# Third tile of a group: the gated product moved in among the statistics, a set of transposes moved ahead of the value products, and GpSimd's operations held by extra waits

**Trace summary.** How to read it: one execution, slowest core, us unless ns; L and a number is a source line. 1 busy time by engine, 2 the same in 40 slices (tenths; PEclk the granted TensorE clock), 3 DMA queues, 4 the chain that set the end, 5 groups by cost and what they waited for, 6 DMA issues and landing times.

```text
span 906.2 us, 17098 instructions
## 1 busy us (share of the span) xinstructions
PE 834.1 (92%) x6557; PEld 597.0 (66%) x6557; DVE 723.9 (80%) x2056; ACT 614.5 (68%) x1183; POOL 112.0 (12%) x100
## 2 busy tenths in 40 slices
PE   3577999999999999999999999999999999999974
PEld 2554666677667766777667766776677666766563
DVE  3336888898889888888889889888888888887963
ACT  2464767868686777868687777867677677767542
POOL 1010000111211111111201111111201111101012
PEclk9788999999999999999999999999999999999988
DMA  9100000000000000000000000000000000000000
GB/s 265 39 24 22 1 24 2 22 2 13 24 13 23 13 24 1 18 19 14 23 13 23 13 24 1 13 24 13 23 14 23 13 24 1 13 23 13 1 13 24
DMA packets 18738, 20.29 MB, mean 22 GB/s; under 512 B 1888, under 2 KB 13024, under 8 KB 18528
## 3 DMA queue, kind: packets, MB, share of 16 engines
q1 hardware_dynamic: 17936, 19.17, 6.7%
q10 hardware_dynamic: 720, 0.02, 0.0%
HBM read 6.86 MB, written 4.19 MB: 12 GB/s over the span
## 4 chain that ended last, share of the span: by engine, by line
PE 55%; DVE 30%; ACT 11%; issue 2%; DMA 1%; POOL 1%; SPq 0%; POOLq 0%; DVEq 0%
PE ps L404 13%; PE ps L353 10%; PE ps L380 5%; DVE P L708 4%; ACT t L503 4%; ACT P_hi L495 4%; PE ps L291 4%; DVE m_half L645 4%; PE ps L363 3%; PE ps L365 3%; PE ps L364 3%; PE ps L284 3%; DVE shift_rows L654 3%; DVE d_half L664 2%; PE ps L386 2%
## 5 line engine op out<-in xcount | busy, mean ns | idle before, releaser
L404 PE MATMUL ps<-fold_vo,U 128*128 128x128 f32 x2048 | 243.9, 278 | 8.8 <-DVE tanh_r L691 6.6
L404 PEld LDWEIGHTS ps<-fold_vo,U 128*128 128x128 f32 x2048 | 240.3, 194 | 16.0 <-issue 10.2
L495 ACT ACTIVATE P_hi<-P 128x1024 f16<-128x1024 f32 x64 | 67.7, 1058 | 181.8 <-DVE P L708 181.8
L503 ACT ACTIVATE t<-ps 128x512 f32<-128x512 f32 x256 | 143.7, 603 | 10.3 <-PE ps L365 3.1
L523 ACT ACTIVATE U<-ps 128x512 f32<-128x512 f32 x256 | 131.7, 603 | 17.1 <-PE ps L386 17.1
L645 DVE TRANSPOSE_TENSOR_REDUCE m_half<-ps 128x16 f32<-128x512 f32 x128 | 89.6, 710 | 53.4 <-PE ps L353 46.7
L353 PE MATMUL ps<-t,zT 128*32 128x512 f32 x1024 | 123.9, 602 | 1.4 <-ACT ps L516 1.4
L719 DVE TENSOR_TENSOR P_lo<-P,P_hi 128x1024 f16<-128x1024 f32 x64 | 78.1, 1220 | 39.7 <-ACT P_hi L495 39.7
L363 PE MATMUL ps<-zT_hi,fold_qk_lo 128*128 128x512 f32 x256 | 101.8, 398 | 0.0
L365 PE MATMUL ps<-zT_hi,fold_qk_hi 128*128 128x512 f32 x256 | 101.3, 396 | 0.0
L364 PE MATMUL ps<-zT_lo,fold_qk_hi 128*128 128x512 f32 x256 | 100.8, 394 | 0.0
(11 more groups left out here) (90 smaller groups left out, 1206.0 us busy)
## 6 DMA issues: line engine op xcount, KB each, us to landing
z_own<-z_parts SPq DMA_DIRECT2D x16, 256.0 KB, 2.4
out_dram<-x SPq DMA_DIRECT2D x16, 256.0 KB, 2.3
z_prev<-z_parts SPq DMA_DIRECT2D x16, 192.0 KB, 2.5
t<-in_L_attn_W_qkv_dram SPq DMA_DIRECT2D x1, 1536.0 KB, 8.5
z_prev<-z_parts SPq DMA_DIRECT2D x16, 48.0 KB, 2.1
x<-in_L_attn_x_dram SPq DMA_DIRECT2D x2, 256.0 KB, 6.2
t<-in_L_attn_W_out_dram SPq DMA_DIRECT2D x1, 512.0 KB, 10.2
cst<-in_constants_dram SPq DMA_DIRECT2D x1, 344.0 KB, 5.1
```

What stands on the lines that cost most here:

```text
L404: op = mm(work(q, "out")[:, 0:128], U[:, h, :, :].rearrange("p b q -> p (b q)"), fold_vo[:, h, :], start=(h == 0), stop=(h == HEADS - 1))
L495: act.activation(P_hi[:, :, :], P[q % 2][:, :, :], ACT.Copy).then_inc(s_phi, 1)
L503: act.activation(t[(s + ahead) % 2][:, h, :], prod(j), ACT.Copy).then_inc(s_tev, 1)
```

**Starting point.**

| what | value |
|---|---|
| time, median of 3 runs | 908.45 us |
| profiled execution, its time and its span | 908.0 us, 906.2 us |
| TensorE matmul (PE) busy | 834.1 us, 92% |
| VectorE (DVE) busy | 723.9 us, 80% |
| ScalarE (ACT) busy | 614.5 us, 68% |
| GpSimd (POOL) busy | 112.0 us, 12% |
| chain that ended last, by engine | PE 55%, DVE 30%, ACT 11% |
| line 404, PE idle before it, of it released by tanh_r (line 691) | 8.8 us, 6.6 us |
| line 380 with z_own, PE idle before it, of it released by t (line 503) | 10.8 us, 10.4 us |
| mean granted TensorE clock | 0.978 |

**Reference program.**

```python
x = x + 0.5 * ffn(layernorm(x))
x = x + attn(layernorm(x))
x = x + 0.5 * ffn(layernorm(x))

def ffn(x):                       # x_prev is x shifted by one token, zero in front
    xr = mu_r * x + (1 - mu_r) * x_prev
    xk = mu_k * x + (1 - mu_k) * x_prev
    return sigmoid(xr @ W_r.T) * (square(relu(xk @ W_k.T)) @ W_v.T)

def attn(x):                      # 16 heads of 64, blocks of 32 tokens
    xn = rms_norm(x) * gamma
    q, k, v = split(xn @ W_qkv)
    p = softmax(mask(q @ k.T / 8))    # keys: the own block and the one before
    return (p @ v * sigmoid(xn @ W_gates + b_gates)) @ W_out
```

**Change tried.** On VectorE the gated product of the second feed-forward (line 691, `gated(1, "v2", ...)`) moves from the start of the third tile to the second tile, behind the softmax sums and ahead of what is left of the statistics. On TensorE the transposes T1 move from behind the value products and the gates to ahead of the value products, right after the transposes zT; T1 and G change places in the list of banks, and ScalarE's copy of T1 moves with it. On GpSimd four waits are added: the first square waits for the factor rows of the last tile, the second square for the shift rows of the second tile, the second addition for the statistics, and the second difference for the gates. The work itself is the same.

```diff
-        (2, "F"), (2, "out"), (2, "zT"), (2, "G"), (2, "T1"),
+        (2, "F"), (2, "out"), (2, "zT"), (2, "T1"), (2, "G"),
...
                     if q == 2 and not late and group(s + 2):
                         turn(2, "zT", z, s_zTp, g + 3, s_z, s_zT)
+                    if q == 2 and not late and group(s + 3):
+                        turn(2, "T1", y[0], s_yTp[0], g + 4, s_y[0], s_yT[0])
                     if q == 2 and late and group(s + 2):
                         gates(2)
-                    if q == 2 and late and group(s + 3):
-                        turn(2, "T1", y[0], s_yTp[0], g + 4, s_y[0], s_yT[0])
...
                         act.activation(zT[cur][:, WINDOW:], work(2, "zT"), ACT.Copy).then_inc(s_zT, 1)
+                    if q == 2 and group(s + 3):
+                        turned(2, "T1", 0, g + 3)
...
-                    if q == 2 and group(s + 3):
-                        turned(2, "T1", 0, g + 3)
...
-                    if q == 2 and group(s - 2):
-                        gated(1, "v2", 1, g - 2)
...
                         for _ in sums(q):
                             next(beside, None)
+                    if q == 1 and group(s - 2):
+                        gated(1, "v2", 1, g - 2)
                     together(beside)
...
                 if group(s + 2):
+                    if scored(s - 1, 3):
+                        pool.wait_ge(s_frows, QUADS * g + 1)
                     square(0, g + 2)
                 if group(s - 2):
                     difference(1, g - 2)
                 if group(s + 2):
                     add(0, g + 2)
                 if group(s - 2):
+                    if scored(s, 0):
+                        pool.wait_ge(s_shiftrows, QUADS * g + 3)
                     square(1, g - 2)
+                    if group(s - 1) or group(s + 2) or group(s + 3):
+                        pool.wait_ge(s_stat, g + 1 - FIRST)
                     add(1, g - 2)
                 if group(s + 3):
+                    if group(s + 2):
+                        pool.wait_ge(s_g, g + 3)
                     difference(0, g + 3)
```

**Outcome.** About level: a run takes 0.48% less time than it did.

The changed kernel takes 903.98 us (median of 6 runs, 903.31 to 905.21) against 908.48 us before (median of 6 runs, 908.43 to 908.83): a ratio of 0.9952, 95% interval 0.9939 to 0.9965. That is faster by 4.5 us, where 10 us were forecast and 903.0 us was the upper end of the range.

A forecast was written before the change was run, and what follows sets the result against it. TensorE was taken to bound the middle of the run; about 0.75 us in 11 slots and about 0.4 us in five made 10 us, giving 898.5 us, range 895.5 to 903.0 us.

The forecast's parts named there:

- The step that failed: Start and end of the run, outside the middle groups: claimed to change by little, with no size given.
- A second term: Five slots with only one of the two parts: claimed to save about 0.4 us each.
- the prediction's own argument that an earlier product buys little: Projection: its 0.45 us wait goes, but TensorE then waits 0.45 us longer at line 380 for ScalarE's copies of t.
- The sum for the full slots: The 11 slots in the middle that have both parts: claimed to save about 0.75 us each.
- the prediction's 0.56 and 0.26 us: Value products: T1 fills TensorE's hole, saving some 0.56 us; GpSimd's waits bring P and the copies about 0.26 us earlier.
- the factor rows of the fourth tile: VectorE: 1.52 us, 0.69 us undisturbed; claimed to buy nothing, as they lie before an idle stretch.

**Why the prediction was wrong.**

**The main cause of the shortfall is in the last slots, and it is the change's own doing.** The slots of the changed kernel won 8.6 us and its end gave 4.7 us back. In each slot the gated product was moved from behind the statistics to ahead of what is left of them once the softmax sums are through. After the last group there are no sums, so "what is left" is all of the statistics, and the product has to wait for values that TensorE starts to make only 3.3 us after the last addition. The last group's statistics start 5.22 us after that addition instead of 0.33 us, and the rest of the program hangs on them: from the addition to the last operation it is 21.22 us instead of 16.52. With the product put back behind the statistics in these slots alone, the kernel took 901.39 us against 909.99 us before in the same comparison, 8.6 us faster; with that order brought into the last slots of the kernel before and nothing else, it took 914.75 us, 4.8 us slower.

**The step that failed** was the sentence that the end and the start change by little; no row stood behind it. For the end it was wrong by 4.7 us. The sum was made for slots that have sums, statistics and a gated product, and the slot behind the last group has only the last two. The trace of before shows that order: the gated product at 890.28 us stands behind the statistics, which began at 886.00 us, and its values come out of TensorE's operations that start at 889.01 us.

**A second term was too high.** Five slots with one of the two parts were put at 0.4 us each, 2.0 us. The first two, with T1 alone, won 0.95 us together. Slots 13 and 14 of 0 to 15, with the gated product alone, lost 0.68 us (0.26 and 0.42), and without its move they are as long as before. The last, slot 15, won 0.20 us up to its last tile, as did the kernel before with only its last slots changed, so that is not the change's. Half a microsecond came of the 2.0. For the slots with the product alone the 0.4 us also went against the prediction's own argument that an earlier product buys little.

**The sum for the full slots was right.** Forecast were 0.75 us a group in 11 slots; a group went from 51.27 to 50.53 us, 0.74 us. The agreement is closer than the terms: the prediction's 0.56 and 0.26 us add to 0.82, and it does not say why it took 0.75. The parts are seen in the third tile on TensorE, from the factors (line 398) to the value products (line 380) and from there to the next scores (line 353):
- T1 ahead of the value products fills TensorE's wait for ScalarE's copies. Some 0.56 us were forecast, 0.48 us came: from line 380 to line 353 it is 2.88 us before and 2.40 us in every kernel with T1 moved. With T1 moved alone no wait is left ahead of the value products, a group takes 50.79 us, and the whole kernel 902.9 us, 7.1 us faster.
- GpSimd's waits were put at 0.26 us by way of VectorE's small operation of line 649, which now takes 0.17 us instead of 0.44. Without them a group is 50.79 us, with them 50.54. From line 398 to line 380 it is 8.79 us before and with T1 alone, and 8.54 us with the waits. The other operation that they free, the factor rows of the fourth tile (1.52 to 0.69 us), was to buy nothing, as it lies before an idle stretch of VectorE; that stretch grew from 1.26 to 2.08 us.
- The gated product's earlier start was said to buy little by itself, since TensorE would only wait later. With the other two parts in and the product at its old place in every slot a group takes 50.54 us and 8.54 us from line 398 to line 380, and with the new place 50.52 and 8.53. The wait at the projection that the profile before showed (0.45 us) was real, but the value products behind it were held by another chain, from P through ScalarE, and took up what was won ahead of them. So this part of the change is worth nothing that can be told from zero in the full slots; it costs 0.7 us in slots 13 and 14 and 4.7 us at the end.

**The clock is not the main cause.** The mean granted clock fell from 0.978 to 0.971 in the profiled executions, which invites the story that a denser kernel is throttled. With the gated product at its old place and all else changed, all four runs had 0.974, as five of the six of the changed kernel, and took 8.0 us off the kernel before, which had 0.974 to 0.978 beside them. So that clock is no reason for the missing time. In the two profiled executions about half of the fall lies in the first 110 us (0.89 before, 0.86 after), where the changed kernel is not behind. The windows of the changed kernel's end show the rest (columns: stretch, us, busy time of PE, PEld, DVE, ACT and POOL with their instructions, granted clock, DMA share, GB/s):

```profile
875.00:877.00 2.00, 2.00 (x12) 2.00 (x11) 0.00 (x0) 0.00 (x0) 0.00 (x0) 0.50 0.00 0
...
885.00:887.00 2.00, 0.00 (x0) 0.00 (x0) 1.54 (x10) 0.11 (x1) 0.07 (x1) 0.50 0.00 0
887.00:889.00 2.00, 0.41 (x2) 0.42 (x3) 0.00 (x0) 1.53 (x4) 1.19 (x1) 0.50 0.00 0
889.00:891.00 2.00, 0.70 (x4) 0.30 (x2) 0.00 (x0) 0.60 (x1) 0.59 (x1) 0.50 0.41 131
```

From 885 to 891 us the clock stands at half, 1.2 GHz instead of 2.4, while TensorE has 0.00, 0.41 and 0.70 us of work in 2 us, because it waits for the late statistics. That low clock comes with the delay; it costs 0.45 us there (the transposes of y take 1.11 us instead of 0.66), which is in the 4.7 us. The stretch at 875 us is another matter, a full TensorE at half clock: the last projection took 5.47 us instead of 3.84, a loss of 1.63 us in this execution. It followed a wait of 2.17 us, but so did the 3.84 us of the kernel before and of the one with the last slots put back; what decides between the two is not shown by these traces. It may be a part of the 1.9 us by which the changed kernel's runs differ among themselves. The kernel before differs by 0.4 us among its runs beside the changed kernel and by 2.1 us in the later comparison (909.3 us at 0.978, 909.9 to 911.4 at 0.974 or 0.975), so one or two microseconds of the shortfall may be such scatter.

**What to carry to other kernels.**

Cost a reordering in every kind of slot that a software pipeline has: a place that is behind the work in the full slots can be ahead of it in the last ones, where the work that gave it its place has dropped out, and nothing hides a wait there. A wait on the bottleneck engine is worth its length only if what follows it isn't held by another chain; look for the next wait on that engine, and fill that one first. What ends a pipeline runs once, but at its full latency: here 4.7 us at the end weighed as much as the gain of six groups (0.74 us each).

**What the runs showed of the hardware.**

- A small VectorE operation can last as long as a GpSimd operation beside it. In the kernel before, one operation of line 635 took 0.95 us instead of 0.17 and ended at 888.98 us, GpSimd's square of 887.92 us at 888.96; with the product moved in the last slots of the kernel before alone, line 629 took 0.71 us instead of 0.17, while GpSimd's addition ran. P (line 706 of the changed kernel), with one operand in PSUM, kept its 1.21 us beside the square. The Trainium skill, page "SBUF — State Buffer", section "SBUF: two separate sides", describes an exclusive lock between GpSimd and a VectorE operation with two SBUF inputs or in a two-port mode, in which the second to come waits; lines 635 and 706 agree with that, and for line 629, with one input, the traces don't show a mode.
- The same last projection of 32 matmuls took 3.84 or 5.46 us, behind the same wait of 2.17 us: 3.84 in four traces, 5.46 or 5.47 in two, of kernels that differ little. In one of the slow two the granted clock was 0.50 in the middle of it (875 to 877 us); in one of the fast ones, with the gated product put back in the last slots, it was 1.00 (875 to 877 us).
